# First expert layer: routing tables and pad rows made inside the routing sweep, and 4096 bytes of descriptor scratch

### Which function is being tuned?

```python
logits = x @ gate_w.T
probs = jax.nn.softmax(logits, axis=-1)
topv, topi = jax.lax.top_k(probs, TOP_K)
topv = topv / jnp.sum(topv, axis=-1, keepdims=True)
W = jnp.zeros((T, E), x.dtype).at[jnp.arange(T)[:, None], topi].set(topv)
h = jax.nn.silu(jnp.einsum('th,eih->tei', x, w1))
routed = jnp.einsum('tei,ehi,te->th', h, w2, W)
gu = x @ shared_gu.T
gate, up = jnp.split(gu, 2, axis=-1)
shared = jax.nn.silu(gate) * up @ shared_down.T
return (routed + shared).reshape(orig_shape)
```

### Which lines change?

The tables' VectorE instructions and the pads' transfers move to the end of the sweep's own program, behind each engine's last work of the sweep, and the second program goes. The constants are made by GpSimd at the sweep's start. The large product of the tables is cut in five pieces, since it is put in a smaller buffer that the sweep already has. The buffer that fills the third sum with zeros is now the pad buffer `blank`. The scratch in which the descriptors of GpSimd's indirect transfers are kept grows from 1024 to 4096 bytes.

```diff
-                zero = sb("zero", [P, D])
+                blank = sb("blank", [P, ROW])
+                tri = sb("tri", [P, E, E])
+                step = sb("step", [P, TILES])
...
                 hf = sb("h", [P, SHARED, S])
+                filled = hf.rearrange("p u (e n) -> p (u e) n", n=NB * TB)
+                jump = hf.rearrange("p u (t e) -> p (u t) e", e=E)
+                JUMP = SHARED * S // E
...
+                        dve.wait_ge(rank_read, NB)
+                        dve.tensor_scalar(pad_at[:], base[:], -1.0, None, ALU.add).then_inc(tables_made, 1)
+                        chain.then(dve.tensor_tensor(count[:], base[:], first[:], ALU.subtract))
...
+                        chain.then(dve.tensor_tensor(filled, starts, counts, ALU.is_lt))
+                        chain.then(dve.tensor_reduce(n_tiles[:], filled, AX.X, ALU.add))
...
+                        chain.then(dve.tensor_tensor(is_owner[:], spread(ends[:], [[0, TILES], [1, E]]),
+                                                     spread(step[:], [[1, TILES], [0, E]]), ALU.is_le))
+                        dve.tensor_reduce(owner[:], is_owner[:], AX.X, ALU.add)
+                        for k in range(0, TILES, JUMP):
+                            n = min(JUMP, TILES - k)
+                            chain.then(dve.tensor_tensor(jump[:, 0:n, :], is_owner[:, k:k + n, :],
+                                                         spread(gap[:], [[0, n], [1, E]]), ALU.mult))
+                            chain.then(dve.tensor_reduce(shift[:, k:k + n], jump[:, 0:n, :], AX.X, ALU.add))
+                        chain.then(dve.tensor_scalar(owner[:], owner[:], float(E - 1), None, ALU.min))
+                        dve.tensor_tensor(is_owner[:], spread(owner[:], [[1, TILES], [0, E]]), spread(which[:], [[0, TILES], [1, E]]),
+                                          ALU.is_equal)
+                        dve.tensor_scalar(w_at[:], owner[:], float(2 * BLOCK), None, ALU.mult)
+                        dve.scalar_tensor_tensor(out=row_at[:], in0=step[:], scalar=float(P), in1=shift[:],
+                                                 op0=ALU.mult, op1=ALU.add)
...
-                            sp.dma_start(by_tile(empty, b), spread(zero[:], [[0, TB], [1, D]])).then_inc(emptied, DMA)
+                            sp.dma_start(by_tile(empty, b), spread(blank[:], [[0, TB], [1, D]])).then_inc(emptied, DMA)
...
-                        for b in range(NB - XW, NB):
-                            sp.wait_ge(*gone(b))
-                        sp.wait_ge(z_stored, DMA * NB)
-                        sp.wait_ge(emptied, DMA * NB)
...
-                with nc.Block() as block:
-                    @block.gpsimd
-                    def _(pool):
-                        pool.memset(blank[:], 0.0)
...
-                    @block.sync
-                    def _(sp):
-                        sp.wait_ge(step_made, 2)
                         for a in sums:
                             sp.dma_start(a[NB * S:NB * S + P, :], blank[:, 0:D]).then_inc(padded, DMA)
...
                         sp.wait_ge(padded, DMA * (2 * E + SUMS))
+                        for b in range(NB - XW, NB):
+                            sp.wait_ge(*gone(b))
+                        sp.wait_ge(z_stored, DMA * NB)
+                        sp.wait_ge(emptied, DMA * NB)
...
-    nc = bacc.Bacc("TRN2", target_bir_lowering=False, num_devices=1, dynamic_dma_scratch_size=1024)
+    nc = bacc.Bacc("TRN2", target_bir_lowering=False, num_devices=1, dynamic_dma_scratch_size=4096)
```

More of the change, by code:

```diff
@@ L1443, in mixture_layer @@
                 pos = [sb(f"positions_{i}", [P, TB, TOP], I32) for i in range(XW)]
-                zero = sb("zero", [P, D])
+                blank = sb("blank", [P, ROW])
+                tri = sb("tri", [P, E, E])
+                step = sb("step", [P, TILES])
+                step_i = sb("step_i", [P, TILES], I32)
+                which = sb("which", [P, E])
+                which_i = sb("which_i", [P, E], I32)
+                count = sb("count", [P, E])
+                n_tiles = sb("n_tiles", [P, E])
+                prefix = sb("prefix", [P, E, E])
+                ends = sb("ends", [P, E])
+                gap = sb("gap", [P, E])
+                owner = sb("owner", [P, TILES])
+                shift = sb("shift", [P, TILES])
                 tok = sb("token", [P, TB])
@@ L1484, in mixture_layer @@
                     sem("chosen"), sem("ranked"), sem("rank_read"), sem("placed"), sem("weighed"))
-                emptied = sem("emptied")
+                emptied, tables_made, padded = sem("emptied"), sem("tables_made"), sem("padded")
                 s_made, s_silu, s_gated, s_hi, s_split = (
@@ L1727, in _ @@
                                 choose(b + 1)
+                        dve.wait_ge(rank_read, NB)
+                        dve.tensor_scalar(pad_at[:], base[:], -1.0, None, ALU.add).then_inc(tables_made, 1)
+                        chain.then(dve.tensor_tensor(count[:], base[:], first[:], ALU.subtract))
+                        chain.then(dve.tensor_scalar(count[:], count[:], 1.0 / P, None, ALU.mult))
+                        starts = spread(step[:], [[0, E], [1, NB * TB]])
+                        counts = spread(count[:], [[1, E], [0, NB * TB]])
+                        chain.then(dve.tensor_tensor(filled, starts, counts, ALU.is_lt))
+                        chain.then(dve.tensor_reduce(n_tiles[:], filled, AX.X, ALU.add))
+                        chain.then(dve.tensor_tensor(prefix[:], tri[:], spread(n_tiles[:], [[0, E], [1, E]]), ALU.mult))
+                        chain.then(dve.tensor_reduce(ends[:], prefix[:], AX.X, ALU.add))
+                        dve.tensor_scalar(gap[:], n_tiles[:], -float(P), float(REGION), ALU.mult, ALU.add)
+                        chain.then(dve.tensor_tensor(is_owner[:], spread(ends[:], [[0, TILES], [1, E]]),
[12 more added lines that the diff above has]
+                                                 op0=ALU.mult, op1=ALU.add)
                     @block.gpsimd
@@ L1734, in _ @@
                         pool.memset(before[:], 1.0)
-                        pool.memset(zero[:], 0.0)
+                        pool.memset(blank[:], 0.0)
+                        pool.memset(tri[:], 1.0)
                         for i in range(XW):
@@ L1738, in _ @@
                         pool.iota(tok_i[:], pattern=[[P, TB]], base=0, channel_multiplier=1)
+                        pool.iota(which_i[:], pattern=[[1, E]], base=0, channel_multiplier=0)
+                        pool.iota(step_i[:], pattern=[[1, TILES]], base=0, channel_multiplier=0)
                         pool.iota(first_i[:], pattern=[[REGION, E]], base=1, channel_multiplier=0).then_inc(const_made, 1)
@@ L1744, in _ @@
                         pool.tensor_copy(base[:], first_i[:])
+                        pool.tensor_copy(which[:], which_i[:])
+                        pool.tensor_copy(step[:], step_i[:])
+                        pool.iota(blank[:, ID:ID + 1].bitcast(I32), pattern=[[0, 1]], base=NB * S, channel_multiplier=1)
+                        pool.affine_select(out=tri[:], in_=tri[:], pattern=[[1, E], [-1, E]], compare_op=ALU.is_ge,
+                                           fill=0.0, base=0, channel_multiplier=0)
                         pool.tensor_copy(first[:], first_i[:]).then_inc(const_made, 1)
```

### What does the profiler show before the change?

How to read it: one execution, slowest core, us unless ns; L and a number is a source line. 1 busy time by engine, 2 the same in 40 slices (tenths; PEclk the granted TensorE clock), 3 DMA queues, 4 the chain that set the end, 5 groups by cost and what they waited for, 6 DMA issues and landing times. The chain is left out here.

```text
span 3640.0 us, 60278 instructions
## 1 busy us (share of the span) xinstructions
PE 2931.9 (81%) x19160; PEld 2160.6 (59%) x19160; DVE 2216.3 (61%) x5285; ACT 1827.4 (50%) x3453; POOL 1552.3 (43%) x1721
## 2 busy tenths in 40 slices
PE   5999999999965655299999417999999999996575
PEld 4667776777654544299999404445455445445564
DVE  4676766676743433444444456877877777873466
ACT  2555555555532222166666434666665665662154
POOL 5364645464436666388888530011111011013456
PEclk9999999999977777699999758999999999995589
DMA  4556565656425555488888873232332322213433
GB/s 102 112 114 117 120 109 112 117 117 112 92 83 175 169 170 172 123 142 145 146 143 144 203 246 69 66 69 53 76 65 53 76 64 53 71 38 125 148 101 93
DMA packets 296876, 410.20 MB, mean 113 GB/s; under 512 B 37246, under 2 KB 243583, under 8 KB 287360
## 3 DMA queue, kind: packets, MB, share of 16 engines
q1 hardware_dynamic: 238592, 317.44, 36.6%
q0 software_dynamic: 57984, 88.91, 12.1%
HBM read 214.31 MB, written 189.27 MB: 111 GB/s over the span
## 5 line engine op out<-in xcount | busy, mean ns | idle before, releaser
L480 ACT ACTIVATE l_probs<-l_ps_exp 128x512 f32<-128x512 f32 (+1 forms) x1792 | 952.3, 568 | 721.6 <-PE l_ps_exp L342 718.6
L319 PE MATMUL l_ps_max<-l_k_stack,l_q_stack 126*128 126x512 f32 (+3 forms) x2048 | 770.9, 396 | 77.9 <-DVE l_row_max L658 26.2
L658 DVE TENSOR_REDUCE l_row_max<-l_ps_max 128x1 f32<-128x512 f32 x1024 | 681.1, 686 | 226.2 <-PE l_ps_max L319 208.9
L342 PE MATMUL l_ps_exp<-l_q_stack,l_k_stack 128*128 128x512 f32 (+3 forms) x2048 | 694.8, 381 | 11.0 <-ACT l_probs L480 10.3
L319 PEld LDWEIGHTS l_ps_max<-l_k_stack,l_q_stack 126*128 126x128 f32 x2048 | 394.1, 193 | 290.0 <-DVE l_row_max L658 194.0
L366 PE MATMUL l_ps_o<-l_probs,l_v_ones 128*32 128x512 f32 (+3 forms) x4096 | 466.3, 528 | 21.3 <-POOL l_probs L707 11.8
L342 PEld LDWEIGHTS l_ps_exp<-l_q_stack,l_k_stack 128*128 128x128 f32 x2048 | 371.3, 192 | 109.9 <-ACT l_probs L480 43.7
L734 POOL TENSOR_TENSOR l_x_residual<-l_x_residual,l_b_out 128x1024 f32<-128x1024 f32 x32 | 76.3, 2384 | 701.0 <-DMA l_x_residual<-x 701.0
L707 POOL TENSOR_SCALAR_AFFINE_SELECT l_probs<-l_probs 128x384 f32<-128x384 f32 (+1 forms) x512 | 197.1, 410 | 332.7 <-ACT l_probs L480 332.7
L1752 POOL DMA_INDIRECT e_sorted_rows<-e_x_rows,e_positions x256 | 268.0, 1047 | 165.5 <-issue 141.9
L2067 POOL DMA_INDIRECT e_sum<-e_y_tile,e_x_tile x181 | 280.5, 1550 | 64.8 <-issue 50.9
(11 more groups left out here) (316 smaller groups left out, 6835.5 us busy)
## 6 DMA issues: line engine op xcount, KB each, us to landing
l_q_stack<-l_q_stacked SPq DMA_DIRECT2D x384, 128.0 KB, 4.3
e_x_tile<-e_sorted_rows SPq DMA_DIRECT2D x272, 138.0 KB
l_q_stacked<-l_q_parts SPq DMA_DIRECT2D x32, 1024.0 KB, 5.7
l_k_stack<-l_k_stacked SPq DMA_DIRECT2D x192, 128.0 KB, 5.5
l_x_to_turn<-x SPq DMA_DIRECT2D x32, 512.0 KB, 5.7
l_k_stacked<-l_k_parts SPq DMA_DIRECT2D x16, 1024.0 KB, 4.9
l_x_residual<-x SPq DMA_DIRECT2D x32, 512.0 KB, 5.7
x<-l_y_out SPq DMA_DIRECT2D x32, 512.0 KB, 4.6
```

What stands on the lines that cost most here:

```text
L319: mm = pe.matmul(m_ps[:, m_bank(part), col:col + w], qs[0:MAX_ROW, hm, qb * P:(qb + 1) * P], kr, start=True, stop=not causal)
L342: mm = pe.matmul(e_ps[:, e_bank(s, bk), col:col + w], kr, qs[:, s, q0:S], start=True, stop=True)
L480: act.activation(probs[:, g % 2, j, c * S:c * S + width[c]], e_ps[:, e_bank(s, c), 0:width[c]], ACT.Exp, scale=SCALE).then_inc(e_exped, 1)
L658: dve.tensor_reduce(col, m_ps[:, m_bank(part), :], AX.X, ALU.max).then_inc(m_reduced, 1)
```

### How fast was the old version?

| | before |
|---|---|
| median of three runs | 3632.48 us |
| the profiled execution's own time | 3641.8 us |
| its span | 3640.0 us |
| granted TensorE clock, mean | 0.908 |
| busy: PE / DVE / ACT / POOL | 81% / 61% / 50% / 43% |
| routing sweep's scatters, first to last | 1071.5 to 1480.4 us |
| GpSimd busy / idle before, at L1752 (256 scatters) | 268.0 / 165.5 us |
| GpSimd busy / idle before, at L2067 into the two new sums (181 adds) | 280.5 / 64.8 us |
| GpSimd busy / idle before, at L2067 into x (91 adds) | 141.1 / 81.5 us |

### What did the forecast say?

The prediction took GpSimd's scatters to bound the sweep. Its terms summed as 3632.5 - 33 - 47 + 12 - 7 = 3557.5 us, rounded to 3558 us, with a range of 3538 to 3598 us.

### Faster or slower?

Change in run time: -2.2%.

The changed kernel takes 3555.97 us, the median of four runs (3555.5 to 3556.94), against 3634.57 us before: a ratio of 0.9781 with a 95% interval of 0.9764 to 0.9798.

The account below looks back on a forecast made before the run.

Parts of the forecast that it names:

- What bounds the sweep: In the sweep, GpSimd's scatters were taken as the bound: TensorE waits 76.8 us for x blocks, freed only as scatters land.
- The second program, 33 us off: Behind the last scatter: the 32.8 us program goes, its tables and pads fitting into VectorE's 40.2 us idle time; 33 us less.
- The stalls, 47 us off: Between GpSimd's scatters: 63 us of waits on a full descriptor ring; four times the ring, a quarter the stalls, 47 us less.
- Table passes against scatters, 12 us given back: At the last scatters: three two-operand VectorE table passes of 4.7 us hold GpSimd up, adding 12 us.
- Other stages, 7 us off: Expert tiles' adds and second mixture: fewer stalls, an estimated 7 us less, since TensorE or VectorE mostly bounds those.

### Why was the prediction right, and where a step of it missed?

The time was forecast at 3558 us with a range of 3538 to 3598 us, and 3555.97 us was measured, with 3634.57 us before (a ratio of 0.9781). Two causes carry it. The larger descriptor scratch ends the stalls between GpSimd's scatters, which ran 62.7 us shorter with the scratch alone. And the tables and pads run beside the last scatters instead of behind them, which brings the first expert tile 30.8 us nearer to the last scatter. The scratch alone, 4096 instead of 1024 bytes in the kernel before, took 3573.34 us against 3639.5 us (a ratio of 0.9816, with an interval of 0.9799 to 0.9832); the moved tables and pads alone, with 1024 bytes, took 3617.29 us (0.9935, 0.9916 to 0.9954).

**What bounds the sweep** was read rightly: GpSimd's scatters, for whose end the buffers of x wait. With the scratch alone they shortened from 408.9 to 346.2 us, and the first expert tile came earlier by the same amount. TensorE, VectorE and ScalarE kept up; in the changed kernel TensorE still waits 33.7 us for blocks of x, where it was 76.8 us.

**The second program, 33 us off.** The step said that the program that made tables and pads behind the last scatter costs 33 us, and that its work fits into VectorE's idle 40.2 us ahead of that point. Measured were 30.8 us, by the time from the last scatter to the first tile (36.2 to 5.4 us). That the idle time was room enough is seen in the trace, where the tables are done 3.1 us before the last scatter starts. That the overlap is what pays is shown by holding the tables back until the last scatters had landed: the first tile then comes 21.0 us later (8.2 us of shorter scatters already counted), and the kernel took 3573.42 us. The pads took longer than the 27 us that was estimated for them, from 1394.4 to 1427.7 us, and end nearly level with the scatters.

**The stalls, 47 us off: this step missed.** It took the 63 us of issue waits above a plain gap for waits on a full ring of descriptors in the scratch, and said that a ring four times as large stalls a quarter as often, which left 16 us. With 4096 bytes GpSimd does not stall at all: the issue waits are 76.8 us over 252 scatters, 0.30 us each, and 62.7 us came off with the scratch alone. That the stalls were a matter of the scratch was right. The law of their number was wrong: thirty-two stalls with 1024 bytes, sixteen with 2048 bytes (39.8 us of waiting beyond the plain gaps), none with 4096 bytes, over 256 scatters. Why one doubling halves them and the next ends them stays open, and so does what a stall waits for, a full ring included: with 1024 bytes eight scatters took 10 us to issue and landed 2.7 us after issue in the median, and the 272 adds of the expert tiles never waited more than 0.9 us for their issue. No size beyond 4096 or between the three was run, and no other pace of the scatters.

**Table passes against scatters, 12 us given back.** The step said that three long VectorE passes with two operands each would hold up a scatter that they meet. Measured were 8.6 us: with both parts the scatters take 354.8 us, with the scratch alone 346.2 us. The mechanism was right and is shown: a scatter that starts inside a two-operand VectorE pass over SBUF waits for its end, and takes 5.40 us instead of 0.96 us behind a pass of 4.68 us. Without the last such pass (the comparison that writes is_owner is left out, every transfer stays) a scatter of 4.3 us vanished and the scatters took 4.5 us less. It was sized too high, since the third operation of 4.7 us was cut into five pieces whose rhythm of 2.51 us nearly equals two scatters (2.53 us), so that all but the first piece begin just behind a scatter's start. The Trainium skill, in "SBUF — State Buffer", section "SBUF: two separate sides", describes an exclusive lock on a port pair that VectorE and GpSimd share, held for a whole instruction, by a VectorE operation with two SBUF inputs too, against a GpSimd one that reads SBUF; whichever starts first has it and the other is blocked. By that rule the trace agrees where VectorE starts first: 5.40 us for a scatter that started 0.12 us into a pass of 4.68 us, and 0.96 us beside a one-operand reduction of 4.69 us. Where GpSimd starts first the trace differs: a pass that started 0.09 us into a scatter of 0.96 us took 4.69 us, no longer than one that started ahead. There the measurement decides: no table pass was held up by a scatter.

**Other stages, 7 us off.** The step expected fewer stalls among the expert tiles' adds and in the second mixture. The traces show 1.4 us net (86.3 us by the spans, 84.9 us of it before the first tile). That is not clear of noise: two traces of the changed kernel itself differ by 4.7 us behind the first tile (2122.0 and 2126.7 us). The second mixture's 64 scatters did shorten by 8.5 us (113.6 to 105.1 us), and by 7.7 us with the scratch alone: their eight stalls are gone. But there the first tile now comes 5.0 us behind the last scatter instead of 3.3 us, and the rest of the kernel behind that tile took 191.2 instead of 188.7 us. The adds among the expert tiles gained nothing, because they had no stalls to lose: with 1024 bytes too, their longest issue wait was 0.9 us. That half of the step was wrong. What lengthened the rest was not tried.

So the sum was closer than its terms, and that it came within 2 us is luck. The stalls were under-counted by 16 us and the given-back time over-counted by 3 us; against that the second program was over-counted by 2 us and the other stages by 6 us. The terms as measured sum to 86.3 us, the difference of the two spans, where 75 us were forecast. The medians differ by 78.6 us, since the profiled execution of before took 3641.8 us against its median of 3634.57 us. When both kernels were measured once more they differed by 91 us (3646.5 and 3555.3 us).

### What carries over to other kernels?

Where GpSimd issues indirect transfers back to back, the engine bounds its stage, and its gaps are of two kinds, one plain (0.30 us here) and one some 2 us long at a regular count of transfers, give the descriptors more scratch before anything else: that one number was worth 1.8% here. Look for such gaps first: the adds of the same kernel had none and gained nothing. Setup work that depends on a sweep's result belongs where its engine is idle while another one still drains; look for the wait ahead of it (40.2 us here). But count what long two-operand VectorE passes cost the GpSimd transfers that they meet: at most one transfer per pass was held up here, so one long pass costs nearly its length, and short ones much less where they fall between two starts.

### What did the runs show of the hardware?

- The stalls follow the size of the scratch in steps: at the 8th and 15th of every sixteen scatters with 1024 bytes, at every sixteenth with 2048 bytes, at none of 256 with 4096 bytes. The second mixture's 64 scatters stall at every eighth with 1024 bytes; with 2048 and 4096 bytes none shows.
- With 1024 bytes the 272 adds, which start about 1.86 us apart where the scatters start 1.26 us apart, show no such stall.
- A scatter that starts 0.12 us into a 4.68 us VectorE pass with two SBUF operands takes 5.40 us; one that starts 0.09 us ahead of such a pass takes 0.96 us, and the pass is not lengthened.
- The expert tiles' adds take 1544 ns with the second program in the kernel and 1552 ns without it, whatever the scratch (1544 ns with the scratch alone, 1552 ns with the tables alone). Over 272 adds this is 2.2 us. What causes it was not looked for.
